# Written-out windows, a moved inner loop and even column halves in a graph kernel's adjacency stage

## The edit

The outer loop over 7 times 14 windows goes away in VectorE's, ScalarE's and TensorE's programs: all 98 windows are written out. The counted loop over late chunks moves from the window's end to ahead of wide row 3. TensorE multiplies a chunk as 416 and 384 columns (13 and 12 tiles) instead of 512 and 288, and each part lies in a bank of its own. The two one-column products that closed a window go; chunk 7 closes it, and the copy waits on its semaphore. ScalarE copies a window in two parts.

```diff
@@ -26,8 +26,9 @@
 WIN = 32
 NCOL = -(-N_NODES // WIN) * WIN
 WINDOWS = NCOL // WIN
-RUN = 14
 MOV = TILES * WIN
+PARTS = ((0, 13), (13, TILES))
+TURN = 3
 STILL = 8
 ASIDE = (3, 7)
 PLAIN = STILL - len(ASIDE)
@@ -178,7 +179,9 @@
         def bank(b, n=512):
             return ps[:, 512 * b:512 * b + n]
 
-        adj_acc = [ps[:, 0:MOV], ps[:, 1024:1024 + MOV]]
+        def adj_acc(b, h):
+            lo, hi = PARTS[h]
+            return ps[:, 1024 * b + 512 * h:1024 * b + 512 * h + WIN * (hi - lo)]
 
 
 
@@ -198,7 +201,7 @@
 
         s_ready = sem("s_ready"); s_oh = sem("s_oh"); s_late = sem("s_late"); s_far = sem("s_far"); s_aside = sem("s_aside")
         s_lo = sem("s_lo"); s_now = sem("s_now")
-        s_chunk = sem("s_chunk"); s_after = sem("s_after"); s_free = sem("s_free"); s_win = sem("s_win"); s_adj = sem("s_adj")
+        s_chunk = sem("s_chunk"); s_after = sem("s_after"); s_free = sem("s_free"); s_adj = sem("s_adj")
 
         s_x = sem("s_x"); s_var = sem("s_var"); s_std = sem("s_std"); s_y = sem("s_y"); s_y3 = sem("s_y3")
         s_agg = sem("s_agg"); s_t12 = sem("s_t12"); s_t3 = sem("s_t3"); s_proj = sem("s_proj"); s_used = sem("s_used")
@@ -594,31 +597,29 @@
                                   None, ALU.is_equal).then_inc(s_late, 1)
 
             plain = [c for c in range(STILL) if c not in ASIDE]
-            with v.Fori(0, WINDOWS // RUN) as i:
-                first, count, before = window_trip(v, i * RUN)
-                nearby(0, i * RUN, first)
-                low_rows(0, i * RUN)
-                for s in range(RUN):
-                    b, w = s % 2, i * RUN + s
-                    for k, c in enumerate(plain):
-                        still_row(w, first, c, k)
-                        if s + 1 < RUN:
-                            if k == 0:
-                                first_next = trip_value(v, w + 1, 0)
-                            elif k == 3:
-                                nearby(1 - b, w + 1, first_next)
-                            elif k == 1:
-                                count_next = trip_value(v, w + 1, 1)
-                    if s + 1 < RUN:
-                        before_next = trip_value(v, w + 1, 2)
-                        v.wait_ge(s_free, w * 2 + 2)
-                        low_rows(1 - b, w + 1)
-                    with v.Fori(0, count) as j:
-                        late_low(w, first, before, j)
-                        for a in range(2):
-                            late_row(first, j, a)
-                    if s + 1 < RUN:
-                        first, count, before = first_next, count_next, before_next
+            first, count, before = window_trip(v, 0)
+            nearby(0, 0, first)
+            low_rows(0, 0)
+            for w in range(WINDOWS):
+                b, more = w % 2, w + 1 < WINDOWS
+                for k, c in enumerate(plain):
+                    if k == TURN:
+                        with v.Fori(0, count) as j:
+                            late_low(w, first, before, j)
+                            for a in range(2):
+                                late_row(first, j, a)
+                    still_row(w, first, c, k)
+                    if more:
+                        if k == 0:
+                            first_next = trip_value(v, w + 1, 0)
+                        elif k == TURN:
+                            nearby(1 - b, w + 1, first_next)
+                            count_next = trip_value(v, w + 1, 1)
+                            before_next = trip_value(v, w + 1, 2)
+                if more:
+                    v.wait_ge(s_free, w * 2 + 2)
+                    low_rows(1 - b, w + 1)
+                    first, count, before = first_next, count_next, before_next
 
             v.wait_ge(s_adj, WINDOWS + 2)
             v.wait_ge(s_w, 16 * n_weights)
@@ -879,22 +880,22 @@
                 act.wait_ge(s_far, w * 2 + (q + 1))
                 a.activation(oh_mv[:, RING + 2 + q, :], far[:, q, :], ACT.Relu, scale=-1.0, bias=1.0).then_inc(s_aside, 1)
 
-            def window_copy(b, w):
-                act.wait_ge(s_win, w + 1)
-                a.copy(A3[:, :, ds(w * WIN, WIN)],
-                       adj_acc[b].rearrange("p (k d) -> p k d", d=WIN)).then_inc(s_adj, 1)
-
-            with act.Fori(0, WINDOWS // RUN) as i:
-                first = trip_value(act, i * RUN, 0)
-                for s in range(RUN):
-                    b, w = s % 2, i * RUN + s
-                    aside_row(w, first, ASIDE[0], 0)
-                    if s:
-                        window_copy(1 - b, w - 1)
-                    aside_row(w, first, ASIDE[1], 1)
-                    if s + 1 < RUN:
-                        first = trip_value(act, w + 1, 0)
-                window_copy(1, i * RUN + RUN - 1)
+            def window_copy(w):
+                act.wait_ge(s_free, (w + 1) * 2 + 2)
+                for h, (lo, hi) in enumerate(PARTS):
+                    last = a.copy(A3[:, lo:hi, ds(w * WIN, WIN)],
+                                  adj_acc(w % 2, h).rearrange("p (k d) -> p k d", d=WIN))
+                last.then_inc(s_adj, 1)
+
+            first = trip_value(act, 0, 0)
+            for w in range(WINDOWS):
+                aside_row(w, first, ASIDE[0], 0)
+                if w:
+                    window_copy(w - 1)
+                aside_row(w, first, ASIDE[1], 1)
+                if w + 1 < WINDOWS:
+                    first = trip_value(act, w + 1, 0)
+            window_copy(WINDOWS - 1)
             act.wait_ge(s_adj, WINDOWS + 2)
             act.dma_start(xs, x.rearrange("(t p) f -> p t f", p=P)).then_inc(s_x, 16)
             n_var = [0]
@@ -1020,40 +1021,32 @@
             pe.sem_inc(s_after, 2)
             pe.sem_inc(s_free, 2)
 
-            def products(b, low, slot, start):
-                for lo in range(0, MOV, 512):
-                    n = min(512, MOV - lo)
-                    last = mm(adj_acc[b][:, lo:lo + n], low, oh_mv[:, slot, lo:lo + n], start=start, stop=False)
+            def products(b, low, slot, start, stop):
+                for h, (lo, hi) in enumerate(PARTS):
+                    last = mm(adj_acc(b, h), low, oh_mv[:, slot, WIN * lo:WIN * hi], start=start, stop=stop)
                 return last
 
-            with pe.Fori(0, WINDOWS // RUN) as i:
-                count, before = trip_value(pe, i * RUN, 1), trip_value(pe, i * RUN, 2)
-                for s in range(RUN):
-                    b, w, k = s % 2, i * RUN + s, 0
-                    pe.wait_ge(s_adj, w + 1)
-                    pe.wait_ge(s_lo, w + 1)
-                    for c in range(STILL):
-                        if c in ASIDE:
-                            q = ASIDE.index(c)
-                            pe.wait_ge(s_aside, w * 2 + (q + 1))
-                            products(b, oh_lo[:, b, :, c], RING + 2 + q, False).then_inc(s_free, 1)
-                        else:
-                            pe.wait_ge(s_oh, w * PLAIN + (k + 1))
-                            products(b, oh_lo[:, b, :, c], k % RING, c == 0).then_inc(s_chunk, 1)
-                            k += 1
-                        if s + 1 < RUN and c == 4:
-                            count_next = trip_value(pe, w + 1, 1)
-                        if s + 1 < RUN and c == 6:
-                            before_next = trip_value(pe, w + 1, 2)
-                    with pe.Fori(0, count) as j:
-                        for a in range(2):
-                            pe.wait_ge(s_late, (before + j) * 2 + (a + 1))
-                            products(b, oh_last[:, :, a], RING + a, False).then_inc(s_after, 1)
-                    for lo in range(0, MOV, 512):
-                        last = mm(adj_acc[b][:, lo:lo + 1], zeros[:, :], zeros[:, 0:1], start=False, stop=True)
-                    last.then_inc(s_win, 1)
-                    if s + 1 < RUN:
-                        count, before = count_next, before_next
+            count, before = trip_value(pe, 0, 1), trip_value(pe, 0, 2)
+            for w in range(WINDOWS):
+                b, k = w % 2, 0
+                pe.wait_ge(s_adj, w + 1)
+                pe.wait_ge(s_lo, w + 1)
+                for c in range(STILL):
+                    if c == TURN:
+                        with pe.Fori(0, count) as j:
+                            for a in range(2):
+                                pe.wait_ge(s_late, (before + j) * 2 + (a + 1))
+                                products(b, oh_last[:, :, a], RING + a, False, False).then_inc(s_after, 1)
+                        if w + 1 < WINDOWS:
+                            count, before = trip_value(pe, w + 1, 1), trip_value(pe, w + 1, 2)
+                    if c in ASIDE:
+                        q = ASIDE.index(c)
+                        pe.wait_ge(s_aside, w * 2 + (q + 1))
+                        products(b, oh_lo[:, b, :, c], RING + 2 + q, False, c == STILL - 1).then_inc(s_free, 1)
+                    else:
+                        pe.wait_ge(s_oh, w * PLAIN + (k + 1))
```

(2 more changed lines are left out.)

## The computation

```python
h = relu(layernorm(x)); x = x + sage(h)      # mean over incoming edges @ W_l + h @ W_r + edge term of a node's last edge
h = relu(layernorm(x)); x = x + gcn(h)       # (h @ W) scaled by rsqrt(deg) at both ends, summed
h = relu(layernorm(x)); x = x + means(h)     # three rounds: mean over incoming edges @ W.T
h = relu(layernorm(x))
z = concat([h[src], h[dst], edge_attr_32])
m = segment_sum(sigmoid(z @ W_f + b_f) * softplus(z @ W_s + b_s), src)
x = x + batchnorm(m) * gamma + beta
```

## Where the time went without the edit

| | before |
|---|---|
| median of 3 runs | 2444.13 us (2442.55 to 2450.78) |
| the profiled execution | 2440.36 us, span 2438.6 us |
| mean granted TensorE clock | 0.794 |
| TensorE busy | 1820.5 us (75%) |
| VectorE busy | 1695.7 us (70%) |
| ScalarE busy | 1188.3 us (49%) |
| GpSimd busy | 1762.6 us (72%) |
| scatters, L362 | 806, the first at 69.0 us, the last at 1213.5 us |
| gathers, L393 | 856, the first at 1234.6 us, the last at 2383.4 us |

### Its profile

How to read it: one execution, slowest core, us unless ns; L and a number is a source line. 1 busy time by engine, 2 the same in 40 slices (tenths; PEclk the granted TensorE clock), 3 DMA queues, 4 the chain that set the end, 5 groups by cost and what they waited for, 6 DMA issues and landing times.

```text
span 2438.6 us, 50345 instructions
## 1 busy us (share of the span) xinstructions
PE 1820.5 (75%) x12761; PEld 1238.5 (51%) x12841; DVE 1695.7 (70%) x4038; ACT 1188.3 (49%) x2039; POOL 1762.6 (72%) x1731
## 2 busy tenths in 40 slices
PE   1630888888886989999867777777777778777775
PEld 0620444444443555555545556565555556555554
DVE  9999877778776355112367777777777777777764
ACT  3103887878884101000145555555555555555551
POOL 1687777777777777777757777777777777777770
PEclk8555999999998999999857777677777776777765
DMA  8011111111111111111122222222222222222252
GB/s 277 26 38 48 23 24 26 28 26 25 29 25 41 28 28 29 29 27 30 26 64 63 61 62 64 61 63 61 64 62 63 62 62 64 63 61 63 62 55 21
DMA packets 148582, 123.95 MB, mean 51 GB/s; under 512 B 95379, under 2 KB 133507, under 8 KB 148488
## 3 DMA queue, kind: packets, MB, share of 16 engines
q0 software_dynamic: 55184, 73.72, 12.5%
q1 hardware_dynamic: 90088, 48.41, 7.7%
q10 hardware_dynamic: 3216, 0.82, 0.1%
HBM read 91.45 MB, written 31.37 MB: 50 GB/s over the span
## 4 chain that ended last, share of the span: by engine, by line
PE 35%; issue 22%; DVE 18%; POOL 16%; DVEq 6%; DMA 2%; ACT 1%; POOLq 0%; ACTq 0%
POOL adj L393 16%; PE ps L1026 7%; PE ps L1060 6%; PE ps L1065 6%; PE ps L1204 5%; PE ps L1207 3%; DVEq L228 3%; DVE arena L582 3%; DMA adj<-table_q,adj 2%; DVE adj L522 2%; DVE adj L524 1%; PE ps L1106 1%; DVE adj L772 1%; PE ps L1105 1%; PE ps L1189 1%
## 5 line engine op out<-in xcount | busy, mean ns | idle before, releaser
L393 POOL DMA_INDIRECT adj<-table_q,adj x856 | 869.3, 1016 | 299.9 <-issue 266.3
L362 POOL DMA_INDIRECT table_e<-payload,edge_at x806 | 833.2, 1034 | 305.9 <-issue 245.4
L1026 PE MATMUL ps<-arena 128*128 128x288 bf16 (+1 forms) x1911 | 432.1, 353 | 179.3 <-DVE arena L582 153.9
L1204 PE MATMUL ps<-adj 68*128 68x256 f32 x856 | 397.7, 557 | 202.5 <-issue 116.4
L1026 PEld LDWEIGHTS ps<-arena 128*128 128x128 bf16 x1960 | 210.6, 141 | 370.7 <-DVE arena L582 222.7
L1207 PEld LDWEIGHTS ps<-adj 128*128 128x128 bf16 x2568 | 252.7, 127 | 110.3 <-issue 61.7
L772 DVE TENSOR_TENSOR adj<-ps,adj 128x512 f32<-128x512 f32 x214 | 147.9, 691 | 225.8 <-PE ps L1207 140.9
L1207 PE MATMUL ps<-adj 128*128 x2568 | 298.2, 273 | 0.0
L1204 PEld LDWEIGHTS ps<-adj 68*128 68x128 f32 x856 | 173.6, 252 | 231.8 <-issue 212.8
L582 DVE TENSOR_SCALAR arena<-arena 128x800 bf16<-128x800 int16 x588 | 242.4, 442 | 67.4 <-PE ps L1026 42.5
L947 ACT CAST adj<-ps 128x512 bf16<-128x512 f32 x214 | 124.0, 580 | 201.2 <-PE ps L1192 200.9
(11 more groups left out here) (225 smaller groups left out, 2816.1 us busy)
## 6 DMA issues: line engine op xcount, KB each, us to landing
table_e<-arena SPq DMA_DIRECT2D x1, 14552.0 KB, 48.6
adj<-table_e SPq DMA_DIRECT2D x214, 68.0 KB
payload<-in_edges SPq DMA_DIRECT2D x62, 221.0 KB, 2.5
adj<-table_q,adj POOLq DMA_INDIRECT x856
table_e<-payload,edge_at POOLq DMA_INDIRECT x806
table_q<-adj SPq DMA_DIRECT2D x5, 320.0 KB, 2.3
arena<-in_x ACTq DMA_DIRECT2D x1, 800.0 KB, 5.6
out_x<-arena SPq DMA_DIRECT2D x1, 768.0 KB
```

The source lines that it names most:

```text
L362: g.indirect_dma_start(out=table_e, out_offset=bass.IndirectOffsetOnAxis(ap=at, axis=0), in_=payload[:, b, c, :], in_offset=None).then_inc ...
L393: g.indirect_dma_start(out=pair_of("gq", k % 2, 512)[:, P * c:P * (c + 1)], out_offset=None, in_=table_q, in_offset=bass.IndirectOffsetOnA ...
L1026: last = mm(adj_acc[b][:, lo:lo + n], low, oh_mv[:, slot, lo:lo + n], start=start, stop=False)
L1204: mm(bank(4 + 3 * b)[:, P * c:P * (c + 2)], pair_of("et", b, 2 * P)[0:2 * PAYLOAD, P * (c // 2):P * (c // 2 + 1)], w_edge, start=True, sto ...
```

## Timing with the edit

Faster: a run takes 0.50% less time than it did.

| | before | after |
|---|---|---|
| median | 2442.55 us (12 runs, 2436.92 to 2450.78) | 2430.75 us (12 runs, 2427.96 to 2433.64) |
| ratio | | 0.9950, 95% interval 0.9939 to 0.9961 |
| profiled execution | 2440.36 us, span 2438.6 us | 2432.24 us, span 2430.1 us |
| last copy of a window (ScalarE) starts | 759.2 us | 663.6 us (its second part) |
| last copy of the projection (VectorE) starts | 1230.2 us | 1136.0 us |

A forecast was written before the change was run, and what follows sets the result against it. The prediction took the end of GpSimd's scatters as the new bound: of 30 to 45 us off the adjacency stage, 12 to 17 us would arrive at the end, the rest becoming waiting. Predicted 2430 us, range 2423 to 2438.

The forecast's parts named there:

- That the scatters cap the gain: Start of the edge layer: with the projection done near 1190 us, the scatters' end becomes the bound; 12 to 17 us arrive.
- The size of the stage's gain: Adjacency stage, about 239 to 757 us: windows of 4.8 to 4.95 us instead of 5.0; stage ends 30 to 45 us earlier.
- the stalls at the outer loop's turns: Adjacency stage: writing the windows out surely removes VectorE's idle times there, 26.5 us in 7, the longest 4.1.
- the way in which the prediction saw the kernel becoming slower: Adjacency stage: 98 written-out windows fetched too slowly, 0.7 us stall each, stage about 45 us longer, kernel 2485 us; slower 0.05.
- That the scatters do not depend on the stage: GpSimd's edge-table scatters beside the adjacency stage: independent of it, the last one issued at 1213.45 us.
- The first gather was to come 12 us earlier: Start of the edge layer: span loads issued near 1219.7 us, first gather near 1222.8, 12 us earlier.
- The order behind the scatters: SyncE behind the last scatter: four small weight loads, five stores of about 0.4 us, the first span load, then the gather.
- That the gathers keep their pace: Edge layer, first gather to the end: GpSimd's gathers, one after another, run at the same pace as before.
- TensorE was to start up to 17 us earlier: First edge matmul, weights before at 1243.69 us: could start 17 us earlier, its two 3.5 us subtractions being ready sooner.

## Looking back

### Why the predicted time was right and two of its steps were not

**The main cause.** The change takes 95.6 us off the adjacency stage (last window copy at 663.6 instead of 759.2 us), and nearly all of it is lost to a wait for GpSimd's 806 scatters, whose end now sets the start of the edge layer. With 208 of the scatters left out of both kernels, the changed one ran 95.5 us faster than the other (2349.82 against 2445.33 us); with all of them, 11.8 us (2430.75 against 2442.55).

**That the scatters cap the gain** was forecast, and holds. The predicted 2430 us lies 0.75 us from the measured median. But it is a sum of steps that erred in both directions, and so it is in part luck. The kernel before, too, was known then by three runs with a median of 2444.13 us; the median of twelve is 2442.55.

**The size of the stage's gain was wrong.** The prediction gave windows of 4.8 to 4.95 us instead of 5.0, and 30 to 45 us in all; measured were 4.29 us and 95.6. It took the counted loop's move to mid-window, the dropped closing products and the even column halves for what could shorten a window, and writing the windows out only for the removal of the stalls at the outer loop's turns (26.5 us). The runs showed the opposite: with the windows written out and nothing else changed the last window copy came at 657.1 us, and with the counted loop moved and nothing else changed it stayed at 760.1. Written out, VectorE's idle time in the stage fell from 104.7 to 15.8 us, of which the stalls at the turns are 24.

What the step most likely missed is the sequencers' register work. In the looped form the semaphore targets and addresses of every window are register arithmetic. From the sources of three lines in the kernel before (duration min/median/max in ns): L581 is the wait for a free slot of a wide row, L614 the wait ahead of the low rows, and L228 the register load from `trip`.

```profile
L581 DVEq ALU_OP  x490: 40/40/49, 240.8 to 754.9; - x164
L581 DVEq FUSED_REGOPS  x98: 53/59/59, 239.9 to 753.8; - x98
```
```profile
L614 DVEq FUSED_REGOPS  x91: 53/53/53, 243.5 to 752.5; - x91
```
```profile
L228 DVEq FUSED_REGOPS  x581: 46/183/224, 237.7 to 752.2; - x194
```

Written out, the first three are gone and L228 has 294 left, all of at least 183 ns, so that 287 short ones went, of 46 ns or more. 490 x 40 + 98 x 59 + 91 x 53 + 287 x 46 ns is 43 us, beside the 24 us of stalls; the two make 67 of the 102 us that writing out alone took off the stage. The rest is not traced to lines. That this arithmetic held VectorE up is read from the traces and was not tested by itself: VectorE's sequencer is 6% of the chain that ended last in the kernel before and 0% in the changed one. TensorE's sequencer lost such work too (ALU_OP and FUSED_REGOPS took 82.0 us of its stage before and 40.5 written out), and how much of the gain is its part stays open. With the windows written out ScalarE is the bound, 98% busy. VectorE's busy time of 443 ns a row also overstated its need: rows that follow one another without a wait start about 0.34 us apart (three of them took 1.09 us in the changed kernel, one 0.42).

For the turns, this trace shows the cost (seven idle times, the longest 4.1 us, and about none when written out). By the Trainium skill, "Runtime: NRT & Kernel Launch", section "Instruction fetch mechanics", prefetch is sequential and a taken branch whose target lies outside the fetched window has to wait for its page. The trace agrees with both: the jump back over 14 windows goes with a stall, and the written-out stream ran without such gaps, against the way in which the prediction saw the kernel becoming slower, by a stall of 0.7 us in each window. That the stalls are waits for a fetch is seen in no trace here.

**That the scatters do not depend on the stage was wrong.** The last one started at 1220.7 us instead of the 1213.45 the prediction built on. VectorE's denser stream slows them: 1.056 us a transfer in mid-stage against 1.031 in the kernel before. Between 240 and 664 us the changed kernel issued 284 of them and the kernel before 292; from there to 1136 us, its stage having ended sooner, it issued 368 against 364. With the windows written out alone a transfer took 1.124 us in mid-stage, the last scatter slipped to 1228.9 us and ate the whole gain (2444.26 us). With half of the columns of VectorE's wide rows taken out of that kernel, ScalarE's and TensorE's work unchanged, the transfer fell to 0.986 us, the last scatter to 1193.6 and the kernel to 2410.40. By the Trainium skill, "SBUF — State Buffer", section "SBUF: two separate sides", VectorE's two-port modes lock GpSimd out of a port pair that both share, and GpSimd then cannot write its transfers' descriptors. The run with half of the columns agrees with that. The lock itself, and whether VectorE's compares run in such a mode, are seen in no trace here.

**The first gather was to come 12 us earlier; it came 2.4 us earlier** (1232.15 against 1234.57 us). The forecast was 1222.8 us, 9.4 less. The order behind the scatters was as forecast. Of the 9.4 us, 7.3 are the later scatters and 2.1 the way from there: the five stores took 3.05 us where 5 x 0.4 had been counted, and the first gather came 3.95 us behind the issue of the span loads and not 3.1.

**That the gathers keep their pace held but for their start.** The time from the first to the last gather shrank from 1148.8 to 1143.0 us. In the kernel before two of the first gathers took about 3.5 us, beside VectorE's two subtractions of 3.5 us each; in the changed kernel the first subtraction runs ahead of the gathers and the second only touches the first one, which took 1.81 us. That accounts for some 4 us of the 5.8. The changed kernel with 208 scatters left out bears it out: there both subtractions fell beside gathers again, which took 3.37 and 3.57 us. So the loss at the scatters was partly paid back by a benefit that the prediction did not have. The two misses cancelled in part: the spans of the two profiled executions lie 8.5 us apart, the medians 11.8, where 12 to 17 had been forecast.

**TensorE was to start up to 17 us earlier** and started 10.5 us earlier (1233.16 against 1243.69). The 6.5 us between are about what the later scatters cost (7.3).

### What to carry to other kernels

Before you price a stage, look for the stream that runs beside it and for who waits at its end: here 95 us of real gain in the stage were worth 12 at the end, and the rest hung on how fast GpSimd's transfers came through. A stage made denser on VectorE can slow indirect transfers that GpSimd issues, so ask where they end, and not only how long they took before. In a looped program count the sequencer's register arithmetic for semaphore targets and addresses, as it may hold up an engine whose instructions look busy for 80% of the time; here writing the windows out took 102 us off the stage, and register arithmetic is the likeliest cause of a good part of it.

### What the runs showed of the hardware

- GpSimd's indirect transfer takes 0.96 us while VectorE sits idle (the last ones of the changed kernel, in VectorE's wait of 85.6 us), and in mid-stage a mean of 0.986 to 1.124 us by what VectorE ran. Halving the columns of eight VectorE instructions a window, from 800 to 400, took the minimum of one from 407 to 303 ns, and the transfer from 1.124 to 0.986 us.
- A gather issued beside a 3.5 us VectorE subtraction of 3,200 f32 columns took about 3.5 us instead of 0.95, and ended 0.8 to 0.9 us after it (in the kernel before, gather 1234.57 to 1238.06 us beside a subtraction from 1233.72 to 1237.21; 3.57 us for the gather at 1240.88).
- The jump back over 14 written-out windows left VectorE idle for up to 4.1 us. For short jumps back these traces show nothing: the counted inner loop made 98 passes in 98 windows.
- A register load from the core's memory took VectorE's sequencer about 0.3 us. Where two stood in a row, in the looped program with the moved inner loop, VectorE was idle for about 1 us in each window, at most 1.4.
